# Four linked changes to a four-layer attention network in one program: group-norm sums, reachable queries, dummy matmuls and packed rotary products

**Profile.** How to read it: one execution, slowest core, us unless ns; L and a number is a source line. 1 busy time by engine, 2 the same in 40 slices (tenths; PEclk the granted TensorE clock), 3 DMA queues, 4 the chain that set the end, 5 groups by cost and what they waited for, 6 DMA issues and landing times.

```text
span 189.3 us, 2784 instructions
## 1 busy us (share of the span) xinstructions
PE 172.7 (91%) x1035; PEld 108.6 (57%) x1045; DVE 93.7 (50%) x240; ACT 67.8 (36%) x141; POOL 34.3 (18%) x58
## 2 busy tenths in 40 slices
PE   7899949999869999999999988999999899999992
PEld 2578616655334676665438745665556387656651
DVE  3452718745745497666350054274433723366662
ACT  2153203771012222783146402246570032317830
POOL 7922068408960000005000000000000000000000
PEclk9999699999969999999999999999999999999999
DMA  5999958991262044000000000620000008600001
GB/s 134 256 246 178 228 152 223 277 264 6 12 137 29 3 134 117 0 0 3 0 0 0 0 3 0 187 64 0 3 0 0 0 26 217 160 16 3 0 0 42
DMA packets 11388, 14.78 MB, mean 78 GB/s; under 512 B 3296, under 2 KB 8704, under 8 KB 11360
## 3 DMA queue, kind: packets, MB, share of 16 engines
q1 hardware_dynamic: 7680, 12.17, 26.4%
q0 software_dynamic: 3248, 2.05, 7.1%
q10 hardware_dynamic: 448, 0.39, 0.7%
HBM read 8.05 MB, written 0.20 MB: 44 GB/s over the span
## 4 chain that ended last, share of the span: by engine, by line
PE 77%; DVE 9%; ACT 5%; DMA 4%; issue 3%; SPq 1%; POOL 0%; DVEq 0%; POOLq 0%
PE PC L887 12%; PE RING L864 9%; PE RING L768 8%; PE PB L901 6%; DMA QS<-RL 4%; PE RING L823 4%; PE PB L768 3%; PE PB L786 3%; PE RING L979 3%; PE RING L1064 3%; PE PA L1070 3%; PE PC L786 3%; PE RING L981 2%; PE PA L956 2%; PE PC L801 2%
## 5 line engine op out<-in xcount | busy, mean ns | idle before, releaser
L768 PE MATMUL RING<-WARM 128*128 128x512 bf16 x129 | 35.5, 408 | 1.9 <-POOL WARM L325 1.3
L496 ACT ACTIVATE PR<-RING 128x512 f32<-128x512 f32 x48 | 26.8, 588 | 8.8 <-PE RING L864 8.7
L887 PE MATMUL PC<-PR,VX 128*32 128x256 f32 x192 | 24.9, 385 | 0.0
L768 PEld LDWEIGHTS RING<-WARM 128*128 128x128 bf16 x135 | 13.0, 105 | 15.6 <-issue 3.7
L690 DVE TENSOR_REDUCE NM<-RING 128x2 fp32r<-128x512 f32 (+1 forms) x32 | 19.9, 652 | 4.0 <-PE RING L823 4.0
L864 PE MATMUL RING<-QS,KS 128*128 128x256 f32 x96 | 20.3, 310 | 1.0 <-ACT QS L489 0.8
L864 PEld LDWEIGHTS RING<-QS,KS 128*128 128x128 f32 x96 | 13.7, 188 | 10.4 <-issue 7.0
L690 DVE TENSOR_REDUCE NM<-PB 128x2 fp32r<-128x512 f32 (+1 forms) x16 | 10.5, 656 | 16.2 <-PE PB L823 16.0
L887 PEld LDWEIGHTS PC<-PR,VX 128*32 128x32 f32 x192 | 9.1, 109 | 8.6 <-ACT PR L496 1.3
L697 DVE STREAM_TRANSPOSE TURNED_U<-PC 128x256 f32<-128x256 f32 x12 | 5.4, 450 | 17.2 <-PE PC L887 9.8
L489 ACT ACTIVATE QS<-PA 4x512 fp32r<-4x512 f32 x20 | 11.2, 577 | 4.5 <-PE PA L839 4.3
(11 more groups left out here) (156 smaller groups left out, 260.7 us busy)
## 6 DMA issues: line engine op xcount, KB each, us to landing
WQKV<-in_w SPq DMA_DIRECT2D x2, 576.0 KB, 7.7
WO<-in_wo SPq DMA_DIRECT2D x4, 288.0 KB, 9.9
QS<-QHL SPq DMA_DIRECT2D x6, 192.0 KB, 6.2
W<-in_ff SPq DMA_DIRECT2D x2, 576.0 KB, 8.1
WQKV<-in_w SPq DMA_DIRECT2D x2, 432.0 KB, 7.3
KS<-in_hot POOLq DMA_DIRECT2D x4, 192.0 KB, 9.7
KS<-KH SPq DMA_DIRECT2D x4, 192.0 KB, 5.9
QS<-RH SPq DMA_DIRECT2D x4, 192.0 KB, 4.8
```

The costliest lines, as they stand in the source:

```text
L496: A(PR[:, h % NPR, :], exponents(l, h)[:, :], ACT.Exp).then_inc(sem("probs"), 1)
L768: M(bank, WARM[:, 0:P], WARM[:, :], start=True, stop=True)
L887: ins = M(columns(h), VX[:, k, h, :], PR[:, h % NPR, k * T:(k + 1) * T], start=(k == 0), stop=(k == 1 and l != 2))
```

**Starting point.**

| what | before |
|---|---|
| time, median of 3 runs | 189.93 us |
| profiled execution: its own time, and its span | 191.16 us, 189.3 us |
| granted TensorE clock, mean | 0.982 |
| busy: PE, DVE, ACT, POOL | 172.7, 93.7, 67.8, 34.3 us |
| share of the chain that ended last: PE, DVE, ACT, DMA | 77%, 9%, 5%, 4% |
| first maxima of the head loop, layers 1 and 2 (start) | 72.15, 122.99 us |
| output projection, layers 1 and 2 (start) | 86.4 + 2.0 = 88.4, 143.6 us |
| group-norm product of layer 2 (start); the dummies ahead of it | 113.20 us; 110.37 to 112.47 us |

**Task.**

```python
x = x + attention_with_relative_position_bias(group_norm(x))      # layer 0
x = x + block(group_norm(x))                                      # layer 1
x = x + neighbourhood_attention(group_norm(x))                    # layer 2: 7x7 window, and 16 registers that all queries see
x = x + attention_with_relative_position_bias(group_norm(x))      # layer 3

def block(flat):                     # layer 1
    ni = layernorm(flat)
    q, k, v = (ni @ wq + bq) * 0.25, ni @ wk + bk, ni @ wv + bv
    q, k = rope(q), rope(k)          # x1*cos - x2*sin, x2*cos + x1*sin; half of the angles are zero
    flat = flat + softmax(q @ k.T + variate_bias) @ v @ wo + bo
    return flat + gelu(layernorm(flat) @ w1 + b1) @ w2 + b2

def neighbourhood_mask(...):         # layer 2: a query sees the keys of 7 rows and 7 columns around it,
    start_h = clip(row - 3, 0, 16 - 7)   # moved inwards at the edges
```

**Modification.** Five things are edited together. (1) Group norm no longer uses `bn_stats` and `bn_aggr`: the sum of a channel comes from `accum_out` of the instruction that writes X, the sum of squares from an ACT Square with `accum_out`; in layer 1 the residual is added ahead of the feed-forward result. (2) In layer 2 the transposed scores, exponents and value products use only the 176 queries that can reach each half of the keys, and the register values come first. (3) The dummies right ahead of the head loops of layers 1 and 2 (4 and 6) go. (4) The swapped products of layer 1's rotary step, 96 columns for q and 96 for k in each chunk, become one product of 112 columns, as only 48 of 96 rows turn. (5) POOL issues layer 2's mask transfers before its memset of QS, and then takes over the last add and the low part of the second query chunk; the memset comes behind them.

```diff
-DMA_WARM = (16, 4, 6, 20)
+DMA_WARM = (16, 0, 0, 20)
+REACH = (SIDE // 2 + 3) * SIDE
+TURNED = HD // 2 * HPC
+KEYS_AT = 64
+PACKED = KEYS_AT + TURNED
...
 # gpsimd
                 if l >= 2:
                     pool.wait_ge(*upto("scores", l - 2, NH))
                     g.memset(QS[l % 2][0:GH, :, :].bitcast(F32), 0.0).then_inc(sem("rows clear"), 1)
-                if l == 2:
-                    pool.wait_ge(*upto("scores", 0, NH))
-                    for block in (ROW_HIGH, COL_HIGH, ROW_LOW, COL_LOW):
-                        pool.dma_start(rows_of(QS[0], block), a["mask"][...]).then_inc(sem("mask rows"), 16)
...
                 if l == 1:
...
+                    pool.wait_ge(*upto("scores", 0, NH))
+                    for block in (ROW_HIGH, COL_HIGH, ROW_LOW, COL_LOW):
+                        pool.dma_start(rows_of(QS[0], block), a["mask"][...]).then_inc(sem("mask rows"), 16)
+                    pool.wait_ge(sem("turned"), 6)
+                    g.tensor_tensor(QF[0:TURNED, 1, :], QF[0:TURNED, 1, :], RF["q"][:, 1, :], ALU.add).then_inc(sem("qf"), 1)
+                    pool.wait_ge(*upto("qh", 1, 2))
+                    g.tensor_tensor(QL[:, 1, :], QF[:, 1, :], QH[:, 1, :].bitcast(F32), ALU.subtract).then_inc(sem("ql"), 1)
...
 # scalar
+            def squares(l):
...
+                    A(SQUARED[:, i, :], X[:, i, :], ACT.Square, accum_out=SUMS[:, i, 1:2]).then_inc(sem("squares"), 1)
...
-                A(PR[:, h % NPR, :], exponents(l, h)[:, :], ACT.Exp).then_inc(sem("probs"), 1)
+                n = 2 * (REACH if l == 2 else T)
+                A(PR[:, h % NPR, 0:n], exponents(l, h)[:, 0:n], ACT.Exp).then_inc(sem("probs"), 1)
...
 # vector, group_norm
-                    V.bn_stats(STAT[:, i, :], X[:, i, :]).then_inc(sem("channel stats"), 1)
...
-                    V.bn_aggr(MS[:, i, :], STAT[:, i, :]).then_inc(sem("channel means"), 1)
...
+                if l == 0:
+                    V.tensor_reduce(SUMS[:, :, 0], X[:, :, :], AX.X, ALU.add).then_inc(sem("sums"), 1)
...
 # vector, the end of layer 1
+                    for i in range(NC):
+                        V.tensor_tensor(X[:, i, :], X[:, i, :], FL[:, i, :], ALU.add).then_inc(sem("x"), 1)
                     dve.wait_ge(sem("ff psum"), 1)
...
+                        V.scalar_tensor_tensor(out=X[:, i, :], in0=PA[0:CC, i * T:(i + 1) * T],
+                                               scalar=vec("b2", i), in1=X[:, i, :], op0=ALU.add, op1=ALU.add,
+                                               accum_out=SUMS[:, i, 0:1]).then_inc(sem("x"), 1)
...
 # tensor
-                    ins = M(s[:, k * T:(k + 1) * T], KS[:, h, KEY0 + k * P:KEY0 + (k + 1) * P], QS[l % 2][:, h, :],
+                    ins = M(half(s, l, k), KS[:, h, KEY0 + k * P:KEY0 + (k + 1) * P], QS[l % 2][:, h, reach(l, k)],
                             start=True, stop=True)
...
+                if l == 2:
+                    for h in heads:
+                        M(columns(h), VR[:, h, :], PG[g % 2][:, :], start=True, stop=False, skip_group_check=True)
                 for k in range(2):
                     for h in heads:
-                        ins = M(columns(h), VX[:, k, h, :], PR[:, h % NPR, k * T:(k + 1) * T], start=(k == 0),
+                        ins = M(columns(h)[:, reach(l, k)], VX[:, k, h, :], half(PR[:, h % NPR, :], l, k),
...
-                            if l == 1:
-                                last = project(swapped_psum(part, m), WP, c0, *ready)
+                            if l == 1 and part == "q":
+                                for k in range(NC):
+                                    chunk_ready(*ready, k)
+                                    last = M(swapped_psum(m), WP[:, k, m * PACKED:(m + 1) * PACKED], XN[:, k, :],
+                                             start=(k == 0), stop=(k == NC - 1))
```

More of the change, by code:

```diff
@@ L38 @@
 KW = REG1 + 32
-WINDOW = NREG + (SIDE // 2 + 3) * SIDE
+REACH = (SIDE // 2 + 3) * SIDE
+WINDOW = NREG + REACH
 GN_GROUP = C // 32
@@ L95, in build @@
         QHL = sb("QHL", [P, NG, T], F32R)
-        RF = [sb(f"RF{i}", [CC, NC, T]) for i in range(2)]
+        RF = {part: sb(f"RF{part}", [TURNED, NC, T]) for part in "qk"}
         RH = sb("RH", [P, NG, T], F32R)
@@ L110, in build @@
         O = [sb(f"O{i}", [P, T]) for i in range(NG)]
-        STAT = sb("STAT", [CC, NC, 6])
-        MS = sb("MS", [CC, NC, 2])
+        SUMS = sb("SUMS", [CC, NC, 2])
+        SQUARED = sb("SQUARED", [CC, NC, T])
         GM = sb("GM", [CC, NC, 2])
@@ L116, in build @@
         WQKV = [sb(f"WQKV{l}", [CC, NC, key_column(l) + 2 * C]) for l in range(LAYERS)]
-        WP = sb("WP", [CC, NC, 2 * C])
+        WP = sb("WP", [CC, NC, NC * PACKED])
         WO = [sb(f"WO{l}", [P, NG, C]) for l in range(LAYERS)]
@@ L122, in build @@
         B1 = sb("B1", [P, FM])
-        VECS = sb("VECS", [CC, 2 * len(VEC)])
+        VECS = sb("VECS", [PACKED, 2 * len(VEC)])
         QBIAS = sb("QBIAS", [P, len(REL_LAYERS), NG])
@@ L127, in build @@
         RELL = sb("RELL", [P, 4, GH * 32], F32R)
-        ROPE = sb("ROPE", [CC, 2, T])
+        ROPE = sb("ROPE", [PACKED, 2, T])
         GAVG = sb("GAVG", [CC, CC])
@@ L203, in chunk_psum, with swapped_rows, swapped_psum @@
             return bank[0:CC, i * T:(i + 1) * T]
-        def swapped_psum(part, i):
-            return (PC[part == "k"] if i else PA if part == "q" else PB)[0:CC, T:2 * T]
+        def swapped_rows(part):
+            return slice(KEYS_AT, PACKED) if part == "k" else slice(0, TURNED)
+        def swapped_psum(i):
+            return (PC[0] if i else PA)[0:PACKED, T:2 * T]
         def rel_part(tile, w, b):
@@ L213, in rel_part, with reach, half @@
             return tile[64:128, :, :].rearrange("p g (r b c) -> p b g r c", r=SIDE, b=2)[:, b]
+        def reach(l, k):
+            if l != 2:
+                return slice(0, T)
+            return slice(T - REACH, T) if k else slice(0, REACH)
+        def half(tile, l, k):
+            n = REACH if l == 2 else T
+            return tile[:, k * n:(k + 1) * n]
         def exponents(l, h):
@@ L236, in build @@
         signals = {name: {l: count for l in range(LAYERS)} for name, count in {
-            "channel stats": NC, "channel means": NC, "stats": 2, "gstats": 1, "ve": 1, "gm": 1, "y0": 1, "xn": 2,
+            "squares": NC, "gstats": 1, "ve": 1, "gm": 1, "y0": 1, "xn": 2,
             "v psum": 1, "k stack": 3 * 16, "max psum": NH, "max": NH, "v": 2, "early psum": 1, "early": 1, "mt psum": NG, "mt": NH // 2 - 1,
@@ L244, in build @@
                     "q stack": {l: 3 * 16 for l in range(LAYERS)}, "later heads": {l: 6 * 16 for l in (1, 2)}}
-        signals |= {"x": {l: 3 * NC if l == 1 else NC for l in range(LAYERS)}}
+        signals |= {"x": {l: 3 * NC if l == 1 else NC for l in range(LAYERS)}, "sums": {0: 1}}
         signals |= {name: {l: count for l in REL_LAYERS} for name, count in {
@@ L265, in loaded, with vec @@
                 eng.wait_ge(sem(f"{name} loaded"), 16)
-        def vec(name, i):
-            return VECS[:, VEC[name] + i:VEC[name] + i + 1]
+        def vec(name, i, rows=slice(0, CC)):
+            return VECS[rows, VEC[name] + i:VEC[name] + i + 1]
         block = ctx.enter_context(nc.Block())
@@ L382, in _ @@
                     scale_keys("w1", WQKV[1])
-                    scale_keys("wp", WP)
+                    loaded(pool, "wp")
+                    for m in range(NC):
+                        keys = WP[:, :, m * PACKED + KEYS_AT:(m + 1) * PACKED]
+                        ins = g.tensor_scalar(keys, keys, QK_SCALE, None, ALU.mult)
+                        if m < NC - 1:
+                            ins.then_inc(sem("pool chain"), 1)
+                            pool.wait_ge(sem("pool chain"), 2)
+                    ins.then_inc(sem("k scaled"), 1)
+                    pool.wait_ge(sem("k scaled"), 2 + SCALED.index("wp"))
                     scale_keys("w3", WQKV[3], Q2)
@@ L392, in _ @@
                                     .then_inc(sem("kr stack"), 16)
+                    pool.wait_ge(*upto("scores", 0, NH))
+                    for block in (ROW_HIGH, COL_HIGH, ROW_LOW, COL_LOW):
+                        pool.dma_start(rows_of(QS[0], block), a["mask"][FREE + block:P:BLOCKS, None, :].to_broadcast([HD, NH, T]))\
+                            .then_inc(sem("mask rows"), 16)
+                    pool.wait_ge(sem("turned"), 6)
+                    g.tensor_tensor(QF[0:TURNED, 1, :], QF[0:TURNED, 1, :], RF["q"][:, 1, :], ALU.add).then_inc(sem("qf"), 1)
+                    pool.wait_ge(*upto("qh", 1, 2))
+                    g.tensor_tensor(QL[:, 1, :], QF[:, 1, :], QH[:, 1, :].bitcast(F32), ALU.subtract).then_inc(sem("ql"), 1)
         @block.scalar
@@ L408, in rel_parts @@
                 A(RELH[:, :, :], RELT[:, :, :], ACT.Copy).then_inc(sem("rel hi"), 1)
+            def squares(l):
+                if l == 0:
+                    loaded(act, "x")
+                for i in range(NC):
+                    if l:
```

(88 more changed lines are left out.)

2 lines of the change are left out of this document (removed).

**Effect.** The edit saved 3.2% of the run time.

The kernel after took 184.69 us (median of 4 runs, 182.75 to 187.10) against 190.11 for the kernel before (median of 4, 189.32 to 191.83). The ratio is 0.9677, with a 95% interval of 0.9614 to 0.9739: 6.1 us faster, by 5.0 to 7.3 (the ratio times 190.11). It compares undisturbed runs only, and so is not the quotient of the medians. The profiled execution took 184.84 us and its span is 183.0 us (189.3 before).

The account below looks back on a forecast made before the run. TensorE and its dependent neighbours were taken to bound the kernel wherever the change touches. Gains of 1.4 + 1.4 + 1.4 + 0.9 + 2.0 + 0.7 = 7.8 us, about 7.3 trusted, gave 182.6 us against 189.93, within 180.2 and 185.4.

Parts of the forecast that it names:

- The memset beside layer 1's group norm: Layer 1's normalising pair and layer norm: moving POOL's memset gives back about 1.4 us, TensorE's held clock about another 1.4.
- Layer 1's front end: Ahead of layer 1's head loop: packed products and removed dummies free TensorE 2.5 us earlier, of which 1.4 us is counted.
- the transfer's landing: Ahead of layer 1's head loop: the landing of the stack limits the 2.5 us gain; 1.4 us is counted.
- Layer 2's start: Head loop of layer 2: it starts about 0.9 us earlier without its six dummies.
- Layer 2's loop: Value products shrink by up to 80 of 256 columns, 1.6 us for six pairs; with scores and exponents some 2.0.
- Group norm: New sums save 0.7 us in layer 2 alone, where the product waits past the dummies; elsewhere ten dummies hold it.
- the dummies of layer 1 could go for nothing: Ahead of layer 1's loop: removing the dummies, about 0.8 us, was counted as part of freeing TensorE 2.5 us earlier.
- a falling clock: Loops 1 and 2 partly at half speed in waits the dummies had filled: some 9 us more, 192 us; slower, chance 0.02.

**Why the prediction was right, and where it was off.**

The forecast was 182.6 us within 180.2 to 185.4; the kernel took 184.69, a ratio of 0.9677 (0.9614 to 0.9739) to the kernel before. The direction and most of the mechanisms held. The sum of the gains was even a little low; what it lacked was a loss.

- **The memset beside layer 1's group norm was the largest term, and its size came out in the profiles.** Forecast: 1.4 us for the wait of VectorE and 1.4 us for TensorE's clock behind it. Measured: the stage from the group-norm product to the projections went from 12.44 to 9.62 us, 2.82 us. Put back into the kernel after, the memset made the stage 13.15 us; moved alone in the kernel before, in two different ways, it made it 9.81 and 9.80 us, where an unedited second profile of the kernel before gave 12.41. So the cause of some 2.6 us of this stage is the memset's place; the new sums and the transfers account for at most the other 0.2 us. That the forecast size fits so well is in part luck, because the collision costs another amount in each execution: the memset began 0.91 us ahead of the two normalising instructions in the profile that the forecast was read from, and 0.11 us ahead in the run that put it back, where the stage grew by 3.53 us. One of the two normalising instructions lasts until the memset ends: 1883 ns, where its twin takes 393. The Trainium skill says the same on the page "SBUF — State Buffer", section "Who interferes with whom": `tensor_scalar` can enter a mode that shares a port pair with GpSimd, and whoever comes second blocks for the whole instruction; this case's traces agree (2683 ns when the memset began 0.11 us ahead of the pair). They show the wait; that it is for the ports, no run here shows. In its new place the memset meets reductions, which take 0.69 us as elsewhere; the same section says that `tensor_reduce` does not contend on this chip, and the trace agrees.
- **Layer 1's front end: forecast 1.4 us, measured 1.65.** The step that the transfer's landing would limit was right: the chain ahead of the head loop now runs through a 2.48 us transfer of keys, and TensorE stands idle for 0.70 us. With the four dummies of this place put back the start didn't move (8.56 us against 8.62 from projections to first maxima product), so the gain comes from the packed products and the earlier transfer and not from the dummies.
- **Layer 2's start: forecast 0.9 us, measured 1.09.** There TensorE goes from its last projection into the first maxima product without a wait, so that the six dummies had been pure delay. No run put them back. They were not without a use, though: of the four profiled kernels without them, the one with all queries put back lost the clock at the start of this loop and took 6.21 us to the first register score, where the others took 4.74 to 4.81.
- **Layer 2's loop: forecast 2.0 us, measured 1.61.** With all queries put back, the part of the loop that ran at full clock took 15.85 us, as before the change, against 14.18: the narrower products are worth 1.67 us and the order of the register values nothing. The term was too large because the scores gained little: a pair of heads' value products went from 1.03 to 0.77 us, and six such pairs give 1.6 us by themselves.
- **Group norm: forecast 0.7 us in layer 2 alone, measured 0.89 there.** Before, the product of layer 2 started at 113.20 us, 0.7 us behind the end of the dummies at 112.47; after, it starts at 109.76 us, right behind dummies that begin at 107.82 and take 2.1. In layers 1 and 3 the step from output projection to group-norm product gained 0.1 us, since ten dummies (2.1 us) still stand ahead of the product. The residual added earlier and the new sums both shorten VectorE's way to the product of layer 2, and no run tells them apart.
- **The step that failed: that the dummies of layer 1 could go for nothing.** The forecast named a falling clock only as the way in which the kernel might become slower, by some 9 us in both head loops. It fell in layer 1's loop alone, and for a few microseconds only: that loop took 17.17 us instead of 16.21, with a granted clock of 0.50 (1.2 GHz) from about 69.5 to 73 us, after 0.70 us of idling. With four dummies put back the loop took 16.39 us, started no later, and the kernel took 182.84 us (0.9575, 0.9498 to 0.9652; the interval overlaps with that of the kernel after, so the stage decides). All three profiled kernels without these dummies start that loop at half clock (17.17, 17.29 and 17.33 us), and none of the five with them does (16.20 to 16.39 us). So the four dummies were worth 0.8 us: TensorE ran them while it had to wait for the transfer anyway.
- **The rest of the gap is layer 0.** It took 45.47 us in the profile of the kernel after and 44.42 in that of the kernel before. The 1.05 us are lost in its head loop, which took 17.20 us instead of 16.09 with a granted clock of 0.50 for about 3.4 us, behind 3.98 us of idling. Three more kernels with the same layer 0 took 16.07 to 16.11 us for that loop, so this loss looks like chance of one execution. The stretch ahead of the loop moves as well: two profiles of the kernel before, unedited, gave 44.42 and 46.58 us for layer 0.

The main cause of the measured gain is thus, by the two profiles, 7.35 us of work and waiting taken away behind layer 0 (144.88 to 137.53 us), of which 2.82 us lie in layer 1's group norm and layer norm (2.6 of them the memset's move), 1.65 and 1.09 us the starts of the two head loops, 1.61 us the narrower loop of layer 2 and 0.89 us the shorter way from layer 1's output projection to layer 2's group-norm product, less 0.96 us for the clock in layer 1's loop (the other 0.25 us are small pieces). The memset and the narrower loop were tested by runs that undid them. In the timed runs, the kernel with the memset put back took 1.8% (3.4 us) more than the one with the four dummies put back, of which 0.8 us are those dummies; with all queries put back the time rose by 0.6 us, which is within the noise. The two starts and the group norm of layer 2 are read from the two traces.

One thing stays open. With the memset moved alone, the stage was 2.6 us shorter in both profiles, but the time of 10 runs each was 0.9978 (0.9927 to 1.0028) and 0.9987 (0.9928 to 1.0047) of the kernel before, where 2.6 us would be 0.986. In one of the two profiles 1.27 us were lost to a low clock in layer 3, in the other layer 0 was 1.0 us longer than in the first profile of the kernel before. The traces show that the collision isn't a fixed amount. GpSimd comes to the memset's old place behind a wait of 7.40 to 9.30 us for a transfer of weights, and in the eight profiles it was there between 0.11 and 2.56 us ahead of the pair; the long instruction took 1.49 us more than its twin at a lead of 0.91 us and 2.29 us more at 0.11, so that by an estimate from these numbers it loses nothing at 2.56. The mean lead is near 1.1 us, so this alone doesn't explain the missing gain. The fastest timed executions of the kernel before had spans of 186.6 us: with 144.8 us behind layer 0, as in both profiles, layer 0 would have taken 41.8 us, less than in any profile (44.42 to 46.81). So there either the collision cost less or layer 0 was shorter, and no trace tells which. That the memset's move is worth 2.6 us in the time of the kernel before is thus not shown.

**What to carry to other kernels.**

Look at what GpSimd does beside a single-source VectorE instruction on the critical path: a memset that nobody waits for can hold it up (1883 and 2683 ns instead of 393 here), and here TensorE did not wait for it at its new place. Take out dummy matmuls only where no wait takes their place; where a transfer still has to land, they cost nothing, and without them the next stage can start at half clock, as layer 1's loop did. Compare kernels stage by stage from marked products: here stages repeated to 0.03 us in two executions, while an unedited stretch with large transfers moved by 2.5 us, and a gain of 2.6 us in one stage didn't show in the time of ten runs. Take a second profile, too, before you price a collision of two engines: how far they overlap can change from one execution to the next.

**What the runs showed of the hardware that was not expected.**

The granted clock fell from 1.00 to 0.50 at the start of layer 2's loop in one kernel (all queries put back) although TensorE was recorded busy for 1.00 us of the microsecond ahead of the fall and for 0.98 us of the one in which it fell, and three kernels with the same products ahead of that place kept 1.00. All four lack the six dummies ahead of this loop. So a busy record ahead of a place is no promise of full clock at it.

The landing of layer 0's stack moved between executions: from projections to the first maxima product it took 20.36 to 22.84 us in eight profiles, and both ends of that range are the unedited kernel before.
